# A two-layer model kernel: batch 3's step sizes moved into the scan stage, and another order of the first periods

**Trace summary.** How to read it: one execution, slowest core, us unless ns; L and a number is a source line. 1 busy time by engine, 2 the same in 40 slices (tenths; PEclk the granted TensorE clock), 3 DMA queues, 4 the chain that set the end, 5 groups by cost and what they waited for, 6 DMA issues and landing times.

```text
span 574.4 us, 8045 instructions
## 1 busy us (share of the span) xinstructions
PE 518.3 (90%) x2712; PEld 234.0 (41%) x2712; DVE 463.9 (81%) x661; ACT 338.6 (59%) x495; POOL 310.2 (54%) x336
## 2 busy tenths in 40 slices
PE   1999667999999999999999998988879999999985
PEld 1533122333333333333333333455555666656543
DVE  5397496799999999999999998786778878778731
ACT  2539869666575666666377621451147776767772
POOL 2000035699799997999979896468641221111210
PEclk9999757899999999999999999999999999999998
DMA  8321691344642535444441214639433324233000
GB/s 247 139 66 72 202 342 50 120 157 136 225 152 102 172 109 193 138 147 147 153 141 62 102 56 93 151 126 209 144 111 86 75 57 104 61 85 80 19 22 18
DMA packets 46974, 69.93 MB, mean 122 GB/s; under 512 B 5579, under 2 KB 23987, under 8 KB 46355
## 3 DMA queue, kind: packets, MB, share of 16 engines
q1 hardware_dynamic: 46774, 69.33, 39.5%
q0 software_dynamic: 160, 0.10, 0.1%
HBM read 57.09 MB, written 11.93 MB: 120 GB/s over the span
## 4 chain that ended last, share of the span: by engine, by line
PE 54%; DVE 18%; issue 12%; ACT 11%; POOL 2%; DMA 1%; SPq 0%; DVEq 0%; POOLq 0%; ACTq 0%
PE bank L594 7%; PE bank L605 6%; PE bank L1200 6%; PE bank L618 6%; PE bank L1183 6%; PE bank L1140 5%; DVE bank L812 5%; PE bank L582 3%; DVE rowmax L1497 3%; PE bank L633 3%; PE bank L1115 2%; ACT dA L724 1%; DVE h L822 1%; ACT probs L1364 1%; PE bank L629 1%
## 5 line engine op out<-in xcount | busy, mean ns | idle before, releaser
L842 POOL TENSOR_TENSOR hC<-h,c_rep 128x1024 f32<-128x1024 f32 x64 | 151.0, 2359 | 96.4 <-DVE h L822 94.1
L822 DVE TENSOR_TENSOR_SCAN h<-dA,bank 128x1024 f32<-128x1024 f32 x64 | 146.3, 2285 | 5.2 <-ACT dA L724 3.2
L1497 DVE TENSOR_REDUCE rowmax<-bank 128x1 f32<-128x384 f32 (+3 forms) x176 | 104.4, 635 | 27.5 <-PE bank L1140 27.1
L724 ACT ACTIVATE dA<-delta_rep,A 128x512 f32<-128x512 f32 (+1 forms) x128 | 81.9, 710 | 29.0 <-DVE h L822 28.8
L848 POOL TENSOR_TENSOR ffn_rows<-ffn_rows,w_rep 128x512 f32<-128x512 f32 x64 | 81.2, 1268 | 9.6 <-PE bank L618 9.6
L594 PE MATMUL bank<-xnP,gate_g 128*128 128x512 f32 x128 | 71.0, 639 | 10.7 <-ACT silu_g L734 10.7
L1364 ACT ACTIVATE probs<-bank 128x896 f32<-128x896 f32 x64 | 59.0, 922 | 36.4 <-PE bank L1183 35.3
L812 DVE TENSOR_TENSOR bank<-du_rep,bank 128x1024 f32<-128x1024 f32 x64 | 78.2, 1222 | 1.5 <-PE bank L582 1.3
L734 ACT ACTIVATE silu_g<-bank 128x512 f32<-128x512 f32 x68 | 38.8, 596 | 65.8 <-PE bank L594 65.7
L605 PE MATMUL bank<-xnP,gate_v 128*128 128x512 f32 x128 | 69.7, 627 | 6.4 <-DVE last_du L330 4.2
L618 PE MATMUL bank<-ffn_rows,down 128*128 128x512 f32 x128 | 68.6, 618 | 0.0
(11 more groups left out here) (172 smaller groups left out, 740.3 us busy)
## 6 DMA issues: line engine op xcount, KB each, us to landing
w_rep<-comb_dram SPq DMA_DIRECT2D x64, 256.0 KB, 3.2
delta_rep<-delta_dram SPq DMA_DIRECT2D x32, 256.0 KB, 3.7
du_rep<-du_dram SPq DMA_DIRECT2D x32, 256.0 KB, 3.6
c_rep<-c_dram SPq DMA_DIRECT2D x16, 256.0 KB, 3.4
q_rows<-q_stack SPq DMA_DIRECT2D x32, 96.0 KB
k_rows<-k_stack SPq DMA_DIRECT2D x32, 96.0 KB
q_free<-q_stack SPq DMA_DIRECT2D x32, 96.0 KB
q_stack<-qk_parts SPq DMA_DIRECT2D x4, 384.0 KB, 3.4
```

Of the source, the lines that this page charges most:

```text
L724: ins = nc.scalar.activation(dA[:, n % A_SLOTS, g, g:], delta_rep[:, r % REP_SLOTS, g, g:], ACT.Exp, scale=scale)
L822: nc.vector.tensor_tensor_scan(row(h[:, n % 2]), row(dA[:, n % A_SLOTS]), row(bank[:, DBU:DBU + 2, :]), 0.0, ALU.mult, ALU.add).then_inc(s ...
L842: nc.gpsimd.tensor_tensor(hC[:, n % C_SLOTS], h[:, n % 2], c_rep[:, q, :].unsqueeze(1).to_broadcast([P, 2, SEQ]), ALU.mult).then_inc(hC_do ...
L1497: nc.vector.reduce_max(rowmax[:, t % 2, i, heads[0]:heads[-1] + 1], src, AX_X).then_inc(max_done, 1)
```

**Old kernel.**

| | us |
|---|---|
| median of 3 runs (lowest, highest) | 572.94 (572.21, 573.22) |
| time of the profiled execution | 576.17 |
| its span | 574.4 |
| busy TensorE, VectorE, ScalarE, GpSimd | 518.3, 463.9, 338.6, 310.2 |
| one scan (L822), mean of 64 | 2.285 |
| one dBu (L812), mean of 64 | 1.222 |
| one hidden product (L800), mean of 64 | 0.663 |
| start to start of dBu in the steady stage (127.17 to 131.21) | 4.04 |
| batch 3's positive part (L330, both halves) | 1.40 |
| batch 3's finish (L368 and L371) | 1.22 and 1.22 |
| one ScalarE table load | 1.28 |
| one fp32 product of 512 columns (two matmul records), high and low clock | 0.86 and 1.71 |

**Computes.**

```python
x = L0_attn_x                                   # (4, 512, 128), float32
xn = _layernorm(x)
x = x + mamba(xn) + mixture_of_experts(xn)      # layer 0
xn = _layernorm(x)
x = x + attention(xn) + swiglu(xn)              # layer 1, 16 heads

# mamba: d_inner 256, 16 states
xi, res = jnp.split(xn @ W_in, 2, axis=-1)
u = jax.nn.silu(causal_conv(xi, 4 taps) + conv_b)
delta_r, Bm, Cm = split(u @ W_x)
delta = jax.nn.softplus(delta_r @ W_dt + b_dt)
A = -jnp.exp(A_log)
h_t = jnp.exp(delta_t * A) * h_(t-1) + delta_t * B_t * u_t
y = (h_t . C_t + u * D) * jax.nn.silu(res);  out = y @ W_out
# mixture: 32 experts of 64 hidden columns, top 4, and a shared expert of 128
silu(g) * v @ down, weighted by the routing
```

**Modification.** Batch 3's z product, Abs, Exp, positive part, Ln, finish and stores become functions that the scan stage calls. The z product comes behind gate(0) on TensorE; Abs and Exp behind the first two decays on ScalarE; the positive part behind the first scan; Ln in period 11; finish behind scan 13; the stores before the weights of period 14's turn. The logarithms of batches 1 and 2 stand next to each other but for one copy (low_rank(3) is a copy, and needs no table), with batch 2's Exp before both. ScalarE makes silu 0 and 1, decays 2 to 5, silu 2 to 7, decays 6 and 7 where it had silu 0 to 3, decays 2 to 4, silu 4 and 5, decays 5 to 7, silu 6 and 7. The hidden products of periods 0 to 2 come one period later on VectorE. TensorE's queue for the first four periods is written out, and the stores of C and of the routing weights come ahead of the first loads of rows.

```diff
@@ -175,20 +175,21 @@
             load_c(sp, T, 0, q)
         store_c(1)
         store_scan(0)
+        store_c(2)
+        sp.wait_ge(comb_ready, 1)
+        sp.dma_start(T["comb_dram"], combT[:]).then_inc(comb_out, 16)
         sp.wait_ge(delta_out[0], 16)
         sp.wait_ge(du_out[0], 16)
         for r in range(2):
             load_rows(sp, T, r, "delta")
             load_rows(sp, T, r, "du")
-        store_c(2)
-        sp.wait_ge(comb_ready, 1)
-        sp.dma_start(T["comb_dram"], combT[:]).then_inc(comb_out, 16)
         sp.wait_ge(comb_out, 16)
         for n in range(W_SLOTS):
             load_weights(sp, T, n)
         store_c(BATCH - 1)
-        for b in range(1, BATCH):
+        for b in range(1, BATCH - 1):
             store_scan(b)
+        T["store_last"] = lambda: store_scan(BATCH - 1)
 
     @block.gpsimd
     def _(pool):
@@ -270,13 +271,13 @@
         nc.scalar.copy(combT[:], bank[:, COMB, :]).then_inc(comb_ready, 1)
         exponential(1)
         absolute(2)
-        low_rank(3)
         exponential(2)
         logarithm(1)
+        low_rank(3)
         logarithm(2)
-        absolute(3)
-        exponential(3)
-        logarithm(3)
+        T["last_absolute"] = lambda: absolute(BATCH - 1)
+        T["last_exponential"] = lambda: exponential(BATCH - 1)
+        T["last_logarithm"] = lambda: logarithm(BATCH - 1)
 
     @block.vector
     def _(dve):
@@ -387,9 +388,9 @@
         nc.vector.tensor_scalar(A[:], A[:], -1.0, None, ALU.mult).then_inc(a_neg, 1)
         positive(2)
         finish(1)
-        positive(3)
         finish(2)
-        finish(3)
+        T["last_positive"] = lambda: positive(BATCH - 1)
+        T["last_finish"] = lambda: finish(BATCH - 1)
 
     @block.tensor
     def _(pe):
@@ -466,7 +467,7 @@
         last.then_inc(comb_turned, 1)
         z(BATCH - 2)
         b_and_c(BATCH - 1, False)
-        z(BATCH - 1)
+        T["last_z"] = lambda: z(BATCH - 1)
 
 
 def load_c(sp, T, b, q):
@@ -541,6 +542,8 @@
         for n in range(1, NN):
             if n == N // 2:
                 sp.wait_ge(T["c_out"][1], 16 * (BATCH - 1))
+            if n == N - 2:
+                T["store_last"]()
             if n == N:
                 sp.wait_ge(T["delta_out"][BATCH - 1], 16)
                 sp.wait_ge(T["du_out"][BATCH - 1], 16)
@@ -668,20 +671,31 @@
 
         spread_b(0)
         gate(0)
+        T["last_z"]()
+        gate(1)
         value(0)
-        gate(1)
+        spread_b(2)
         gate(2)
+        gate(3)
         value(1)
-        spread_b(2)
-        gate(3)
+        down(0)
+        value(2)
         gate(4)
-        for n in range(1, NN):
+        spread_b(4)
+        value(3)
+        gate(5)
+        gate(6)
+        sums(0)
+        down(1)
+        gate(7)
+        value(4)
+        for n in range(4, NN):
             b, i, x = n // N, n % N, unit(n)
             if n == NN - 1:
                 low_rank_products()
                 mamba(0)
                 value(x + 1)
-            if n % 2 == 1 and n > 1:
+            if n % 2 == 1:
                 spread_b(n + 1)
             if i == 0 and b > 0:
                 gate(x + 3)
@@ -744,16 +758,16 @@
         act.wait_ge(T["a_neg"], 1)
         for n in range(2):
             decay(n)
-        for x in range(4):
+        T["last_absolute"]()
+        T["last_exponential"]()
+        for x in range(2):
             silu(x)
-        for n in range(2, 5):
+        for n in range(2, A_SLOTS):
             decay(n)
-        for x in range(4, 6):
+        for x in range(2, 8):
             silu(x)
-        for n in range(5, 8):
+        for n in range(A_SLOTS, 8):
             decay(n)
-        for x in range(6, 8):
-            silu(x)
         for n in range(4, NN):
             i, x = n % N, unit(n)
             if n % 4 == 0:
@@ -770,6 +784,8 @@
                 silu(x + 4)
                 if i == N - 1:
                     silu(x + 5)
+            if n == N - 5:
+                T["last_logarithm"]()
             if n % 8 == 1 and n > 1:
                 keep_y(n // 8 - 1)
             if i == 1 and n > 1:
@@ -799,6 +815,7 @@
                 dst = hidden[:, i % 2, :]
             nc.vector.tensor_tensor(dst, silu_g[:, x % G_SLOTS, :], bank[:, V_BANK, :], ALU.mult).then_inc(hidden_done, 1)
 
+        dve.wait_ge(T["u_ready"], BATCH)
         nc.vector.memset(dA[:, :, 1, 0:1], 0.0).then_inc(zero_set, 1)
         dve.wait_ge(zero_set, 1)
         row = lambda t: t.rearrange("p k t -> p (k t)")
@@ -808,10 +825,12 @@
             dve.wait_ge(T["du_in"][r % REP_SLOTS], 32 * (r // REP_SLOTS + 1))
             if n > 0:
                 dve.wait_ge(scan_done, n)
+            else:
+                dve.wait_ge(T["low_kept"], BATCH)
             spread = bank[:, B_BANK, :].unsqueeze(1).to_broadcast([P, 2, SEQ])
             nc.vector.tensor_tensor(bank[:, DBU:DBU + 2, :], du_rep[:, r % REP_SLOTS], spread, ALU.mult
                                     ).then_inc(dBu_done, 1)
-            if i == 0 and n > 0:
+            if i == 0 and n > 0 or n == 3:
                 expert_hidden(x - 1)
             if n == NN - 1:
                 expert_hidden(x)
@@ -821,7 +840,14 @@
                 dve.wait_ge(hC_done, n - 1)
             nc.vector.tensor_tensor_scan(row(h[:, n % 2]), row(dA[:, n % A_SLOTS]), row(bank[:, DBU:DBU + 2, :]), 0.0,
                                          ALU.mult, ALU.add).then_inc(scan_done, 1)
-            expert_hidden(x + 1 if n == NN - 1 else x)
+            if n == 0:
+                T["last_positive"]()
+            elif n < 3:
+                expert_hidden(x - 1)
+            else:
+                expert_hidden(x + 1 if n == NN - 1 else x)
+            if n == N - 3:
+                T["last_finish"]()
 
     @block.gpsimd
     def _(pool):
```

**Effect.** The edit cost 1.3% of the run time.

The changed kernel takes 581.32 us (median of 4 executions, 580.77 to 581.78) against 572.91 for the kernel before on the same chip: a ratio of 1.0131, 95% interval 1.0105 to 1.0157. It is slower by 1.3%. The profiled execution took 581.00 us, its span is 578.9 us.

What follows compares the result with a forecast made beforehand. From its sixth period the scan stage was taken as set by VectorE, 4.04 us a period. Sixth scan -10.7, finish +1.4, logarithm allowance +0.5 gave -8.8 us: predicted 564.2 us, range 560.5 to 568.5.

Steps and rivals of the forecast that it cites:

- The start of the scans: Scan stage's beginning: first scan near 70.8 us, 7 us earlier; sixth scan near 97.5, 10.7 us earlier than 108.23.
- two VectorE operations of 1.22 us, 2.4 us, of which about 1 is absorbed: Batch 3's finish after scan 13: 2.4 us of VectorE work, entering the sum as +1.4 us.
- the absorption: At the batch boundary: about 1 of the finish's 2.4 us vanishes where VectorE waits for TensorE anyway.
- everything that the sixth scan gains reach the end: From the sixth period VectorE sets the scan stage; bringing the sixth scan forward brings the end forward, less later VectorE additions.
- the logarithm in period 11: On ScalarE: batch 3's logarithm with its table load (2.3 us) fits idle time; 0.5 us allowed.
- The way to the other side: First eight periods: TensorE at 1.71 us a product holds the sixth scan past 108, plus 2.4 finish: 575 us; slower 0.03.

**Why the prediction was wrong.**

The forecast was 564.2 us, faster by 8.8; measured were 581.3 against 572.9. The main cause: batch 3's finish, two VectorE operations put behind scan 13 (scans are counted from 0), was taken for 2.4 us with 1 of it absorbed, and cost 9.5 us in the trace. With it reduced to one column of each half, and the rest of its work left out, the kernel took 571.3 us, 10.0 less, and ran ahead of the kernel before (ratio 0.9947).

- **The start of the scans was right in kind.** Taking batch 3's Abs, Exp and Ln out from ahead was to bring the first scan to 70.8 us and the sixth, scan 5, to 97.5. The trace has 72.81 and 98.82, so 9.4 us gained at the sixth scan where 10.7 were forecast. Two matmul products ahead of them ran at the low clock (3.74 us for four records where they had taken 1.95), which set batch 2's Abs back by 1.9 us. Whether they do differs between executions: in two other kernels with the same start they took 1.95, and the first scan came at 70.13 and 71.54.
- **The step that failed: "two VectorE operations of 1.22 us, 2.4 us, of which about 1 is absorbed".** The duration was read where GpSimd was idle (before its first multiply). From 107 to 140 us GpSimd is busy for 30.6 of 33 us in the kernel before, and in the changed one, at 138 to 144 us, the operations took 3.03 and 2.18 us while GpSimd's weighting went from 1.27 to 2.25. The same operations with one operand in PSUM (and what they compute left out) took 1.21 and 1.22. The Trainium skill, "SBUF — State Buffer", section "Who interferes with whom", says that a VectorE instruction with two SBUF inputs contends with a GpSimd instruction that reads SBUF, and that one with at most one SBUF input, outside the 2-port modes, does not; by that rule the first form waits and the second does not, and both traces agree.
- **The second half of that step, the absorption, had the wrong sign.** VectorE feeds TensorE: each value product waits for the hidden product ahead of it. The delay of 5.15 us left TensorE idle for 5.11 us, and it came back at a granted clock of 0.58 over the next 12 us, between the 1.2 and the 2.4 GHz levels on the mean, with steps of its queue that started 1.7 to 2.0 us apart where they had started 0.96 to 1.14 apart. The batch boundary, where VectorE waits for TensorE (1.14 us in the kernel before), then took 10.11 us instead of 5.75: from a value product to the shared expert's, TensorE needed 9.56 us for work that had taken 5.20, and the difference is the same 4.36. So 5.15 + 4.36 = 9.5 us. With the PSUM operand, which takes the wait for GpSimd away and leaves 2.4 us of VectorE work, 2.5 + 3.2 = 5.7 us remain (576.3 us timed). So the wait for GpSimd is some 3.8 us, and the work itself with the pause that it makes 5.7, by the traces. No run keeps the work and the high clock, so the part of the clock rests on these rows. The Trainium skill, "TensorE: Matmul & The Clock Gate", section "What's actually happening", has the clock at two levels set by how busy TensorE has lately been; the low products behind these pauses agree.
- **A loss of 4.4 us had no term at all.** The prediction let everything that the sixth scan gains reach the end, less work added to VectorE. Of ScalarE it priced only the logarithm in period 11 (0.5 us allowed), and that did fit in idle time: the scans around it kept 4.04 us. But decays 6 and 7 had gone behind silu 7 and ended near 100.5; the next rows of delta may only be loaded over the old ones after them, and SyncE's queue holds the routing weights behind that load. ScalarE waited 1.28 us for delta, served three decays before the next silu, and TensorE idled 3.64 us and came back at the low clock; scans 8 and 9 came 7.90 and 4.57 us behind the ones ahead of them instead of 4.04. With decays 6 and 7 ahead of silu 7, and silu 8 behind it, both kept the pace and the kernel took 573.0 us (ratio 0.9989). With silu 8 alone moved, the loss went on to the next period.
- **The way to the other side was the wrong one.** It had TensorE at the low clock through the first eight periods hold the sixth scan beyond 108 us. TensorE was at the high clock from about 85 us, and the loss came after the sixth scan.

The account by the traces: -9.4 at the sixth scan, +4.4 at scans 8 and 9, +9.5 from scan 13 to 16, together +4.5, which is the shift of the last scan (348.96 to 353.48). The timed difference is 8.4 us. Of the 3.9 us between, 3.3 are that the traced execution of the kernel before took 576.17 us where its median is 572.91; executions of that kernel alone range from 571.6 to 576.8, and no trace is of one near the median. By times, taking the finish out gave back 10.0 us and the other order of decays and silus 8.4; no run has both.

**What to carry to other kernels.**

Work moved into a stage where GpSimd is nearly always busy must be priced with GpSimd running: a VectorE operation with both inputs in SBUF took 2.2 to 3.3 us there instead of 1.22, and one with an input in PSUM kept its 1.22. A delay on the engine that feeds TensorE can be paid twice, once as itself (5.15 us here) and once as products at the low clock (4.36 us), as it was where TensorE was about to set the pace. When a stage is brought forward, follow the loads that its first steps release: a slot is freed by the last reader in the new order, and the queue behind that load waits too.

**What was not expected of the hardware.**

- Pauses of TensorE of 2.47, 2.75 and 1.89 us were each followed, one or two steps of its queue later, by the low clock: rows of 2.07 and 2.08 us for the two records of a product, which are 1.02 to 1.13 us long at the high clock.
- A pause of 1.67 or 1.68 us ahead of the last periods stands in all eight traces, at the same place of the queue. In five of them the four records of W_out's product behind it took 1.98 or 1.99 us, in the other three 3.29, 3.38 and 3.41.
- Behind pauses of like length at the same place (3.64 and 3.55 us) the products were back at the high clock by 113.4 us in one trace and by 120.2 in the other, and the two periods cost 4.4 and 7.5 us.
- VectorE and GpSimd operations that both read two inputs from SBUF took turns. In each of the four meetings on record the VectorE operation of 1.22 us ended 1.07 to 1.09 us behind the end of the GpSimd operation beside it, so that it took 2.18 to 3.27 us; the three GpSimd operations of 1.27 us that started meanwhile took 2.24 or 2.25.
